# Local attention weighs raw tokens through a folded value-output weight, instead of projected values

### What does this kernel compute?

```python
DIM, DEPTH, HEADS, DIM_HEAD, WINDOW, QK_SCALE = 128, 6, 16, 64, 32, 8.0

def attn_layer(x, Wqkv, qs, ksc, Wo):        # x: 2048 x 128, already shifted by shift_tokens
    q, k, v = split(x @ Wqkv, 3)             # 1024 columns each
    q, k, v = (to_heads(q), to_heads(k), to_heads(v))          # 16 heads of 64
    q, k = l2norm(q) * qs, l2norm(k) * ksc
    q = q * cos * scale + rotate_half(q) * sin * scale
    k = k * cos / scale + rotate_half(k) * sin / scale
    out = local_attention(q, k, v)
    return out.reshape(n, 1024) @ Wo         # Wo: 1024 x 128

def local_attention(q, k, v):                # windows of 32 queries see 64 keys: their own and the last window
    sim = einsum('bhwie,bhwje->bhwij', q, k) * QK_SCALE
    attn = softmax(where(mask, -max, sim), -1)
    return einsum('bhwij,bhwje->bhwie', attn, v)

for i in range(DEPTH):
    x = attn_layer(shift_tokens(x), ...) + x
    x = ffn_layer(shift_tokens(x), ...) + x
```

### What does the change do?

For each head the value weight (128 x 64) and the output weight (64 x 128) are multiplied on the chip into one 128 x 128 matrix, 16 matmuls a layer, done in four parts in four steps of the layer before. The two value chunks of the projection go; the token tile itself is turned (one transpose) and stored, and windows are made of its 128 columns, where they had 1056. A weighing matmul now has 64 token rows of 128 columns as weights and the softmax weights of all eight heads of a half for one block of 32 queries as 256 moving columns: 8 matmuls instead of 64. Its result needs no turning. The output takes 16 matmuls instead of 8. The weights are divided by their sums before they are turned: a sum, a reciprocal and half of the product on VectorE, the other half on GpSimd. Turning and storing the weights moves to directly before the weighing, and the orders of ScalarE and VectorE change with it.

```diff
-        vn = sb("ll_vn", [P, 2, 2, PAIRS, VROW])
+        vn = sb("ll_vn", [P, 2, P])
+        wc = sb("ll_wc", [P, 2, 2, PAIRS, P])
...
-        vw = sb("ll_vw", [P, 2, BLOCKS, PAIRS, VROW])
+        vw = sb("ll_vw", [P, 2, BLOCKS, P])
...
-        rec = sb("ll_rec", [P, 2, 2, 4])
-        otok = sb("ll_otok", [P, 2, 2, 4, LD])
-        ots = sb("ll_ots", [P, PAIRS, P])
+        sums = sb("ll_sums", [P, PAIRS, 2])
+        rec = sb("ll_rec", [P, PAIRS, 2])
+        zt = sb("ll_zt", [P, 2, BLOCKS, PAIRS, WIN])
...
-        o_ps = so[:, :, 0:4 * VROW].rearrange("p r (j n) -> p r j n", j=4)
+        z_ps = (so, ring)
...
                         if i >= 2:
                             pe.wait_ge(raw_ready, 4 * k + i - 1)
                             pe.wait_ge(sq_ready, 4 * k + i - 1)
+                        elif k and i:
+                            pe.wait_ge(raw_ready, 4 * k)
+                            pe.wait_ge(sq_ready, 4 * k)
+                            if folding(k - 1) is not None:
+                                pe.wait_ge(folds_kept, 4 * (k // NT + 1) + folding(k - 1) + 1)
                         elif k:
-                            pe.wait_ge(values_ready, 2 * (k - 1) + i + 1)
+                            pe.wait_ge(values_ready, k)
                         if i == 0:
                             pe.wait_ge(xs_ready[par], 32 * (k // 2 + 1))
                             if k % NT == 0 and k:
-                                pe.wait_ge(qkv_in, 48 * (k // NT))
-                        pe.matmul(proj[:, i % 2, :], xs[:, par, :], lw.qkv[:, parity(k), i * GW:(i + 1) * GW],
+                                pe.wait_ge(qk_in, 32 * (k // NT))
+                        pe.matmul(proj[:, i % 2, :], xs[:, par, :], lw.qk[:, parity(k), i * GW:(i + 1) * GW],
                                   start=True, stop=True).then_inc(projected, 1)
+                    def turn_tokens():
+                        if not a:
+                            return
+                        pe.wait_ge(raw_ready, 4 * k + 3)
+                        pe.wait_ge(sq_ready, 4 * k + 3)
+                        pe.transpose(proj[:, 0, 0:P], xs[:, par, :], c.ident[:]).then_inc(x_turned, 1)
+                    def fold_into(bank, part):
+                        rows = slice(HALF * (part // 2), HALF * (part // 2) + LD)
+                        for j in range(4):
+                            p = 4 * (part % 2) + j
+                            m = pe.matmul(bank[:, j * P:(j + 1) * P], lw.wv[rows, p, :], lw.wo[rows, p, :],
+                                          start=True, stop=True, skip_group_check=True)
+                        m.then_inc(folded, 1)
+                    def fold():
+                        if k == 0:
+                            for part in range(4):
+                                fold_into((ring, so)[part // 2][:, part % 2], part)
+                        part = folding(k)
+                        if part is None:
+                            return
+                        pe.wait_ge(raw_ready, 4 * k + 4)
+                        pe.wait_ge(sq_ready, 4 * k + 4)
+                        if part == 0:
+                            pe.wait_ge(wo_in, 32 * (k // NT + 1))
+                        fold_into(proj[:, 1], part)
...
                     def turn_weights(i):
                         if not c_:
                             return
-                        pe.wait_ge(weights_ready, kc + 1)
-                        if kc and i == 1:
-                            pe.wait_ge(o_stored, 2 * kc)
-                        if kc and i == 0:
+                        pe.wait_ge(weights_ready[i], kc + 1)
+                        if b:
+                            pe.wait_ge(q_stored, 2 * kb + i + 1)
+                        elif i:
+                            pe.wait_ge(z_stored, 4 * kc)
+                        else:
                             pe.wait_ge(y_added, kc)
                         turn(i, lambda j: pw[:, 4 * i + j].rearrange("p r n -> p (r n)"), w_turned)
...
                         if not b:
                             return
                         pe.wait_ge(k_normed, 2 * kb + 2 - i)
-                        if c_:
-                            pe.wait_ge(w_stored, 2 * kc + 2 - i)
+                        if kc >= 1 and i:
+                            pe.wait_ge(z_stored, 4 * kc)
+                        elif kc >= 1:
+                            pe.wait_ge(y_added, kc)
+                        elif kb:
+                            pe.wait_ge(q_stored, 2 * kb)
+                        else:
+                            pe.wait_ge(folds_kept, 4)
                         turn(i, lambda j: rp[:, pb, i, j * P:(j + 1) * P], k_turned)
...
-                    def turn_out(i):
+                    def weigh(half):
                         if not c_:
                             return
-                        pe.wait_ge(out_ready, 2 * kc + i + 1)
-                        if b:
-                            pe.wait_ge(q_stored, 2 * kb + i + 1)
-                        else:
-                            pe.wait_ge(w_stored, 2 * kc + 2 - i)
-                        turn(i, lambda j: otok[:, i, j // 2, 2 * (j % 2):2 * (j % 2) + 2].rearrange("p j d -> p (j d)"),
-                             o_turned)
-                    def weigh(half):
-                        if not c_:
-                            return
-                        if half:
-                            pe.wait_ge(out_ready, 2 * kc + 1)
-                        else:
+                        if half == 0:
                             wait_windows(pe, kc)
                             pe.wait_ge(w_stored, 2 * kc + 2)
-                        for p in range(4 * half, 4 * half + 4):
-                            for blk in range(BLOCKS):
-                                rows = slice(WIN * blk, WIN * blk + WIN)
-                                for r in range(2):
-                                    keys = slice(HALF * r, HALF * r + KEYS)
-                                    m = pe.matmul(o_ps[rows, r, p % 4, :], pts[keys, p, rows],
-                                                  vw[keys, par, blk, p, :], start=True, stop=True,
-                                                  skip_group_check=True)
+                        for j in range(2):
+                            blk = 2 * half + j
+                            for r in range(2):
+                                keys = slice(HALF * r, HALF * r + KEYS)
+                                m = pe.matmul(z_ps[half][:, r, j * PAIRS * WIN:(j + 1) * PAIRS * WIN],
+                                              vw[keys, par, blk, :], pts[keys, :, WIN * blk:WIN * blk + WIN],
+                                              start=True, stop=True, skip_group_check=True)
                         m.then_inc(weighted, 1)
...
                         if c_:
-                            pe.wait_ge(out_ready, 2 * kc + 2)
+                            pe.wait_ge(z_stored, 4 * kc + 2)
...
                     def write_out():
                         if not c_:
                             return
-                        pe.wait_ge(o_stored, 2 * kc + 2)
-                        if kc % NT == 0 and kc:
-                            pe.wait_ge(wo_in, 16 * (kc // NT))
-                        for p in range(PAIRS):
-                            m = pe.matmul(y_ps, lw.wo[:, parity(kc), p, :], ots[:, p, :],
-                                          start=(p == 0), stop=(p == PAIRS - 1))
+                        pe.wait_ge(z_stored, 4 * kc + 4)
+                        if kc % NT == 0:
+                            pe.wait_ge(folds_kept, 4 * (kc // NT + 1))
+                        for r in range(2):
+                            for p in range(PAIRS):
+                                m = pe.matmul(y_ps, wc[:, parity(kc), r, p, :], zt[:, r, :, p, :],
+                                              start=(r == 0 and p == 0), stop=(r == 1 and p == PAIRS - 1))
...
                     project(0)
                     project(1)
-                    turn_weights(1)
-                    turn_weights(0)
                     gate(gate_g, 0)
                     gate(gate_g, 1)
                     down(down_g)
                     turn_keys(1)
-                    weigh(0)
                     turn_keys(0)
                     project(2)
-                    weigh(1)
                     turn_queries(0)
                     center(norm_g)
                     turn_queries(1)
+                    turn_weights(0)
+                    turn_weights(1)
+                    weigh(0)
                     project(3)
                     variance(norm_g)
                     gate(gate_g, 2)
                     up(up_g, 2)
-                    project(4)
-                    turn_out(1)
-                    turn_out(0)
+                    weigh(1)
                     score()
-                    project(5)
+                    turn_tokens()
```

(192 more changed lines are left out.)

21 lines of the change are left out of this document (11 added, 10 removed).

### Where does the old version spend its time?

The page is one execution under the profiler, slowest core; times in us unless marked ns, Lnnn a source line. Parts: engine busy times, 40 slices in busy tenths (PEclk is TensorE's granted clock), DMA queues, the critical chain, the costliest instruction groups (busy, mean ns, idle before and its releaser), DMA issues. The chain is left out here.

```text
span 6048.9 us, 182928 instructions
## 1 busy us (share of the span) xinstructions
PE 5472.2 (90%) x75696; PEld 3129.3 (52%) x75696; DVE 4317.5 (71%) x6171; ACT 3658.5 (60%) x6894; POOL 2387.9 (39%) x1785
## 2 busy tenths in 40 slices
PE   8777999767998999999999995999799999999998
PEld 5423444322333666666666662333366666666665
DVE  4345666246774988888888884777488888888886
ACT  1222555333665777777777772566577777777776
POOL 3100000000000766666766760000376666666664
PEclk8888999887999999999999997899899999999999
DMA  0022110011101333333333222110133333233332
GB/s 13 11 50 27 27 27 2 8 32 26 17 17 42 78 85 81 82 81 81 83 79 92 71 71 56 20 30 1 61 84 82 86 75 93 72 88 76 85 76 57
DMA packets 221138, 336.64 MB, mean 56 GB/s; under 512 B 49330, under 2 KB 97266, under 8 KB 219282
## 3 DMA queue, kind: packets, MB, share of 16 engines
q1 hardware_dynamic: 207724, 296.40, 21.1%
q10 hardware_dynamic: 12600, 28.68, 1.9%
HBM read 80.96 MB, written 10.56 MB: 15 GB/s over the span
## 5 line engine op out<-in xcount | busy, mean ns | idle before, releaser
L953 ACT ACTIVATE s_p<-ca_s 128x512 f32<-128x512 f32 (+3 forms) x1920 | 912.6, 534 | 875.7 <-PE ca_s L829 525.8
L1769 POOL TENSOR_TENSOR ll_tm<-ll_raw,ll_tab 128x512 f32<-128x512 f32 x768 | 1114.3, 1461 | 595.0 <-ACT ll_raw L1449 593.1
L992 DVE TENSOR_REDUCE ca_mx<-ca_a 128x1 f32<-128x1024 f32 (+2 forms) x960 | 988.9, 1061 | 464.3 <-PE ca_a L829 330.3
L1757 POOL TENSOR_TENSOR ll_rp<-ll_rp,ll_tm 128x512 f32<-128x512 f32 x768 | 1043.6, 1359 | 432.9 <-DVE ll_rp L1617 402.8
L1216 PE MATMUL ll_proj<-l_qkv,ll_xs 128*128 128x512 f32 x2304 | 1174.9, 608 | 20.7 <-DMA ll_xs<-l_xa 19.0
L1617 DVE TENSOR_TENSOR ll_rp<-ll_raw,ll_tab 128x512 f32<-128x512 f32 x768 | 819.1, 1067 | 0.0
L854 PE MATMUL ca_a<-ca_k,ca_q 72*128 72x512 bf16 (+3 forms) x1920 | 579.2, 373 | 141.3 <-DMA ca_k<-s_k 116.1
L1648 DVE TENSOR_TENSOR ll_rp<-ll_rp,ll_rn 128x512 f32<-128x512 f32 x768 | 598.0, 819 | 63.2 <-ACT ll_rn L1518 61.7
L884 PE MATMUL ca_s<-ca_q,ca_k 75*128 75x512 bf16 (+3 forms) x1920 | 588.4, 363 | 13.5 <-ACT s_p L953 11.2
L871 PE MATMUL ca_o<-s_p,s_v 128*32 128x512 f32 (+3 forms) x3840 | 473.6, 566 | 65.5 <-DVE s_ot L1014 60.2
L1627 DVE TENSOR_REDUCE ll_ss<-ll_sq 128x8 f32<-128x512 f32 x768 | 519.2, 676 | 11.0 <-ACT ll_sq L1440 10.8
(11 more groups left out here) (237 smaller groups left out, 8544.2 us busy)
## 6 DMA issues: line engine op xcount, KB each, us to landing
ll_vw<-ll_vn SPq DMA_DIRECT2D x1152, 132.0 KB
ll_vw<-ll_vn SPq DMA_DIRECT2D x768, 66.0 KB
l_qkv<-l_qkv ACTq DMA_DIRECT2D x30, 512.0 KB
ll_xs<-l_xa SPq DMA_DIRECT2D x384, 32.0 KB, 1.9
lf_xs<-l_xb SPq DMA_DIRECT2D x96, 128.0 KB
ca_q<-s_q SPq DMA_DIRECT2D x81, 128.0 KB
ca_k<-s_k SPq DMA_DIRECT2D x81, 128.0 KB
l_wo<-l_wo ACTq DMA_DIRECT2D x10, 512.0 KB
```

Of the source, the lines that this page charges most:

```text
L953: act.activation(pt[:, s % 3, h, off:GW], s_ps[:, k % 3, off:GW], ACT.Exp).then_inc(b_exp, 1)
L992: dve.tensor_reduce(mx[:, h:h + heads, i, s], scores[:, :, 0:width], AX.X, ALU.max).then_inc(event_done, 1)
L1757: pool.tensor_tensor(rp[:, par, i, :], rp[:, par, i, :], tm[:, i % 2, :], ALU.add).then_inc(rotated, 1)
L1769: pool.tensor_tensor(t, r, w.to_broadcast([P, 8, 2, LD // 2]), ALU.mult).then_inc(scaled_sin, 1)
```

### How long did it take before?

| what | value |
|---|---|
| median of 3 runs | 6043.76 us (6034.4 to 6055.34) |
| profiled execution | 6050.99 us, span 6048.9 us |
| busy over the whole span | TensorE 5472.2 us (90%), VectorE 4317.5 us (71%), ScalarE 3658.5 us (60%), GpSimd 2387.9 us (39%) |
| granted TensorE clock, mean | 0.945 of full |
| stretch 2300 to 3600 us, projection matmuls (line 1216) | 890 instructions, 451.7 us busy |
| the same stretch, output matmuls (line 1312) | 1189 instructions, 144.9 us busy |
| the same stretch, score mask matmuls (line 1293, 64x512 bf16) | 140 instructions, 27.3 us busy, mean of one 387 ns |
| the same stretch, TensorE idle before weighing matmuls (line 1274) | 20.1 us |

### Faster or slower?

Change in run time: +7.3%.

The changed kernel takes 6486.95 us (median of 4, 6478.76 to 6497.27) against 6049.55 us for the kernel before in the same comparison: a ratio of 1.0726, 95% interval 1.0697 to 1.0756. It is slower by 437 us, about 2.3 us in each of the 192 steps. The forecast was 6090 us, with a range of 5890 to 6350.

The account below looks back on a forecast made before the run. TensorE was taken as the limit, busy 387.6 of 400 us. Per step, 4.9 us off, 3.9 on, and new waits of 1.0 and 0.3 were put at net 0.25 us slower, times 192 about 50 us: 6090 us, range 5890 to 6350.

Parts of the forecast that it names:

- TensorE sets the pace before: In both stacks of the kernel before, TensorE was taken as the limit: busy 387.6 of 400 us, VectorE 337 us.
- A net gain of 1.0 us of TensorE a step: On TensorE's path in each step, work and waits removed minus matmuls and turns added, claimed as 1.0 us gained.
- 4.9 us taken off: Per step: two projection chunks, eight output turns, the old weighing and about 0.3 us of waits around it leave TensorE's path.
- 3.9 put on: Per step: eight more output matmuls 1.8 us, one turn 0.12, folding 0.22 and the new weighing 1.8.
- matmuls on the two halves of the rows overlap: In the new weighing, pairs of matmuls should overlap, so eight take 1.8 us instead of 3.4 us.
- 1.0 us of new waiting for stores: Before the weighing, ScalarE has three stores of 0.5 to 0.6 us to finish: TensorE waits 1.0 us a step.
- 0.3 us before the output: Before the output matmuls, whose last stores follow the second weighing, TensorE waits 0.3 us more a step.
- VectorE grows by 0.3 us a step: VectorE's work rises by about 0.3 us and fills 15 of 17.8 us a step, so it gives no slack back.

### Why was the prediction wrong?

The forecast was 6090 us, about 50 us slower than before, and 437 us slower was measured. That it would be slower was right, with a chance of 0.57, and one of its reasons, waits for ScalarE's stores, is a part of the cause. The larger part wasn't in the forecast.

The main cause is the place of the division of the softmax weights. It stands on VectorE between the scores and the norms of the queries, on the loop that joins the scores of one tile to those of the next: VectorE's maximum and subtraction, its norms of the keys, the division, its norms of the queries, then TensorE's turns, weighings and next scores. And it puts GpSimd's work beside the norms of the queries. With the division moved behind the query norms, and no other change, the kernel took 6268 us: 219 of the 437 us came back. The next part is that TensorE turns the queries and the weights and weighs at once, so that it stands still for ScalarE's stores. With the last projection chunk, 0.86 us of matmuls, put into the largest of these gaps alone, the kernel took 6338 us: 149 us came back. With both moves it took 6202 us, 285 us less. The other 152 us have no cause that was shown: with both moves VectorE is busy 95% of the time and TensorE 94%.

Point by point:

- **TensorE sets the pace before: right.** With the output matmuls done twice the old kernel took 305 us more, 1.6 us a step. In the changed kernel TensorE's work no longer set it: with half of the output matmuls left out, 1.8 us a step, it took 6482 us in one run, for 6487. The prediction carried the balance of TensorE's work over to a kernel in which another loop is longer, and that was its first fault.
- **A net gain of 1.0 us of TensorE a step: too much.** It was made of 4.9 us taken off (0.3 of it waits) and 3.9 put on. The timeline of the changed kernel shows the two new weighings at 1.07 and 0.97 us from start to next start, 2.0 us instead of 1.8, a folding matmul at 0.27 instead of 0.22 and the token turn at 0.17 instead of 0.12. That leaves 0.4 us of matmuls. That matmuls on the two halves of the rows overlap held, but it was luck in part: it was read from two mask matmuls that took 0.39 us together, and the mean of 387 ns set beside it is of matmuls in such pairs and not of one alone, so that line doesn't show what a pair saves. In busy time even this isn't seen: without the division, at the full clock, a step has 16.9 us of TensorE against 17.0 before. I read the rest as the tails of the blocks, which count as busy when a wait follows them; no run isolates that.
- **1.0 us of new waiting for stores and 0.3 us before the output: the first about right, the second wrong.** The profile has 0.84 us a step before the weighing and 0.35 us before the last turn of the weights, 1.2 us. The output hardly waits (2.5 us in the whole run). The terms as written also add up to 0.3 us a step slower and not to 0.25, which is 10 us in all and changes nothing.
- **VectorE grows by 0.3 us a step, and all that this does is to give no slack back: wrong, and the step that failed.** Its busy time went from 14.8 to 17.0 us a step. The division itself is 2.1 us (sum 1.21, reciprocal 0.25, product 0.69) for 1.8 us of the old one. The rest is in operations that the change doesn't touch: the norms went from a mean of 819 to 1189 ns over the run, 1.5 us a step for four of them. The prediction counted VectorE's amount and did not follow its order. TensorE's wait for the query norms, 0.94 us a step, is not in it at all. Nor is the lower granted clock, 0.98 and 0.96 in the two stacks, which were at 1.00 before: of the 424 us that the two stacks grew by, 306 are more waiting of TensorE and 119 more busy time.

Why the norms slow is seen in the changed kernel's timeline: two norms took 1.28 us while GpSimd had almost nothing to do, and 3.21 us while it ran the other half of the division (1.55 us) and then its sines. With the division left out the norms had a mean of 684 ns. The Trainium skill, on the page "SBUF — State Buffer", section "Who interferes with whom", states that a VectorE instruction with two SBUF inputs contends with a GpSimd instruction that reads SBUF, and that the ports they share are an exclusive lock. The slowing agrees with the contention, 1.6 us for a norm that takes 0.68 us alone; no run here isolates a lock.

In one step of four, where the gelu of a group of tiles falls, the division comes later still. ScalarE has the gelu and the reload of its table (1.49 and 1.28 us) ahead of the exponentials that the division needs, and VectorE stood still for it: in 17 of the 66.5 steps between 2300 and 3600 us, 35.8 us in all. One such step of the changed kernel, from ScalarE's gelu to the weighing; the last line has the busy times of 20 us around it, and its 0.83 is the granted clock:

```profile
2259.64 1.49 ACT L1620 ACTIVATE lf_h<-lf_h 128x1536 f32<-128x1536 f32 x1
2261.15 1.28 ACT L1621 ACT_TABLE_LOAD   x1
2262.44 1.06 ACT L1585 ACTIVATE ll_p<-ll_p 128x1024 f32<-128x1024 f32 x1
2263.53 1.22 DVE L1720 TENSOR_REDUCE ll_sums<-ll_p 128x16 f32<-128x1024 f32 x1 [2.08 <-ACT ll_p L1585]
2265.68 3.21 DVE L1711 TENSOR_TENSOR ll_rp<-ll_rp,ll_rn 128x512 f32<-128x512 f32 x2
...
2267.27 0.66 PE L1269 MATMUL ll_ring<-ident,ll_rp 128*128 128x128 f32 x4 [0.98 <-DVE ll_rp L1711]
2268.94 0.97 PE L1269 MATMUL ll_ring<-ident,ll_rp 128*128 128x128 f32 x4 [1.02 <-DVE ll_rp L1711]
2269.71 2.13 PE L1269 MATMUL ll_ring<-ident,ll_p 128*128 128x128 f32 x8
2272.68 2.08 PE L1316 MATMUL ll_so<-ll_pts,ll_vw 64*128 64x256 f32 x8 [0.84 <-ACT ll_pts L1499]
...
2264.00:2284.00 20.00, 17.17 (x212) 12.00 (x211) 16.72 (x22) 11.72 (x23) 14.29 (x10) 0.83 0.06 14
```

Behind the waits of 0.98 and 1.02 us the turns and the weighing take twice their time (2.08 us for a weighing of 1.14), and the granted clock is 0.83 over these 20 us, 0.57 over the 8 us from 2268 and 1.00 over the 4 us before that. For that moment the clock is mostly at its lower level of 1.2 GHz, and the late division costs twice, as a wait and as slower matmuls.

Why leaving out half of the output matmuls brought nothing in the changed kernel, while doing them twice cost the old one 305 us, follows from the loop: the row of the output matmuls runs beside VectorE's way from the scores to the query norms. VectorE waited for it only 0.3 us a step, and TensorE waits for the norms afterwards. With half of the matmuls left out TensorE's waits rose from 2.1 to 3.3 us a step.

Open is how the last 152 us (with both moves, against before) divide between VectorE's slower cosine products, the remaining waits of TensorE (1.2 us a step against 0.6), and a TensorE load that did not fall. Also not separated is the division's own time from the slowing that GpSimd's half causes; the kernel with the division left out took 6199 us, which shows the two together, 288 us. And the change puts more of VectorE's and ScalarE's work in another order (the cosine products, the sums of squares, the norms of the keys before the output is added), which no run took back by itself.

### What carries over to other kernels?

When a change takes work off the busiest engine, follow the loop through all engines from one tile to the next, with the durations and in the order of each engine's program, before the gain is counted: here a division of 2.1 us and a store of 0.6 us on that loop outweighed all that was taken off. A new operation on an engine that works in a fixed order belongs behind whatever another engine is waiting for; here that held though its own result was needed later in the same step. And when GpSimd gets work, look at which VectorE operations with two inputs in SBUF it will fall on, for their time in the profile before is not the time that they will have.

### What did the runs show of the hardware?

- VectorE's product of two SBUF operands, 128x512 f32, takes 0.68 us with GpSimd idle and 1.6 us with GpSimd in products of the same kind; GpSimd's own sine product takes 1.27 us alone and 1.7 us beside it. In the kernel with both moves VectorE's busy time of a step is 17.3 us for 14.8 before, and the division is only 0.3 of these 2.5 us.
- f32 matmuls on the two halves of the rows overlap, but not fully: four matmuls of 64 rows by 128 columns with 256 moving columns took 1.07 and 0.97 us. By the 0.86 us of a 512-column projection, four of 256 columns would take 1.72 us one after another and 0.86 us two at a time (an estimate from the profile).
- The granted clock fell towards its lower level of 1.2 GHz (0.57 of full over 8 us) behind the waits of 0.98 and 1.02 us of the step shown above, and the weighing took 2.08 instead of 1.14 us there. In the kernel with half of the output matmuls, where TensorE waited 3.3 us a step, the mean granted clock of the stretch was 0.96 against 0.99. It was not expected that part of the time saved by leaving out matmuls would go into slower ones.
